# Attention by pairs of heads: values ahead of the transposes in each step

**Profile.** How to read it: one execution, slowest core, us unless ns; L and a number is a source line. 1 busy time by engine, 2 the same in 40 slices (tenths; PEclk the granted TensorE clock), 3 DMA queues, 4 the chain that set the end, 5 groups by cost and what they waited for, 6 DMA issues and landing times. The chain is left out here.

```text
span 4701.8 us, 68228 instructions
## 1 busy us (share of the span) xinstructions
PE 3282.2 (70%) x22190; PEld 2149.5 (46%) x22190; DVE 2698.6 (57%) x8554; ACT 1862.3 (40%) x5208; POOL 1020.1 (22%) x1244
## 2 busy tenths in 40 slices
PE   5776877566776776777576767667676676668666
PEld 3554455334544544544443444434444454445444
DVE  3655555135554564555456655556566677666766
ACT  1543455123331431433333323233354556455645
POOL 0433244031431342243100000000020222022202
PEclk9888888778887887888777878788787898888878
DMA  2000000210000000000000000000000000000000
GB/s 87 3 2 4 2 2 2 96 46 4 1 3 3 1 3 3 1 3 3 35 1 0 0 0 0 0 0 0 0 1 3 3 0 3 3 3 0 3 3 2
DMA packets 21294, 38.66 MB, mean 8 GB/s; under 512 B 2172, under 2 KB 16541, under 8 KB 19928
## 3 DMA queue, kind: packets, MB, share of 16 engines
q1 hardware_dynamic: 18792, 32.09, 2.0%
q0 software_dynamic: 2304, 4.37, 0.4%
HBM read 28.13 MB, written 8.68 MB: 8 GB/s over the span
## 5 line engine op out<-in xcount | busy, mean ns | idle before, releaser
L579 POOL TENSOR_TENSOR prob<-prob,rsum 128x512 f32<-128x512 f32 x512 | 522.2, 1041 | 835.0 <-DVE rsum L544 835.0
L472 PE MATMUL banks<-bigB,bigA 64*128 64x256 f32 (+1 forms) x3072 | 434.5, 407 | 109.5 <-ACT prob L596 79.3
L531 DVE TENSOR_REDUCE nmax<-banks 128x4 f32<-128x1024 f32 x256 | 312.6, 1224 | 178.1 <-PE banks L472 177.5
L500 PE MATMUL banks<-probT,bigC 128*64 128x256 f32 (+1 forms) x3072 | 396.8, 380 | 15.0 <-DVE bigA L549 15.0
L472 PEld LDWEIGHTS banks<-bigB,bigA 64*128 64x128 f32 x3072 | 266.9, 200 | 240.2 <-ACT prob L596 141.7
L486 PE MATMUL banks<-w_const,prob 64*128 64x64 f32 x5632 | 266.2, 234 | 98.7 <-ACT probT L609 50.1
L486 PEld LDWEIGHTS banks<-w_const,prob 64*128 64x128 f32 x5632 | 230.8, 146 | 216.5 <-POOL prob L579 145.5
L596 ACT ACTIVATE prob<-banks,nmax,tiny 128x256 f32<-128x256 f32 x512 | 284.4, 567 | 79.4 <-DVE nmax L538 78.7
L596 ACT ACTIVATE prob<-banks,nmax 128x256 f32<-128x256 f32 x512 | 238.6, 480 | 85.5 <-DVE nmax L531 83.0
L555 DVE COPY probT<-banks 128x512 f32<-128x512 f32 (+1 forms) x384 | 239.7, 624 | 16.1 <-PE banks L486 16.1
L500 PEld LDWEIGHTS banks<-probT,bigC 128*64 128x64 f32 x3072 | 192.7, 138 | 104.7 <-ACT probT L609 22.5
(11 more groups left out here) (369 smaller groups left out, 7046.3 us busy)
## 6 DMA issues: line engine op xcount, KB each, us to landing
home_l<-in_l1f SPq DMA_DIRECT2D x1, 2321.5 KB, 13.2
bigA<-in_l0f SPq DMA_DIRECT2D x4, 578.0 KB, 3.8
bigB<-in_l0f SPq DMA_DIRECT2D x4, 578.0 KB, 5.8
home_l<-in_l2f SPq DMA_DIRECT2D x1, 2312.0 KB, 9.9
home_l<-in_l1a SPq DMA_DIRECT2D x1, 2176.0 KB, 8.2
home_l0a<-in_l3a SPq DMA_DIRECT2D x1, 2120.0 KB, 9.6
home_l0a<-in_l0a SPq DMA_DIRECT2D x1, 2048.0 KB, 10.3
slots<-prob SPq DMA_DIRECT2D x2, 1024.0 KB, 6.8
```

The lines of the kernel that those rows point to most:

```text
L472: mm = nc.tensor.matmul(bank[2 * (i % 2) + e][:, qc * S:qc * S + keys[qc]], bigA[half(e), c, b * S + qc * P:b * S + qc * P + P], keys_of(c ...
L500: mm = nc.tensor.matmul(bank[6][half(e), q0:S], bigC[:, b * SC + kc, v_col(2 * c + e):v_col(2 * c + e) + HD], probT[:, i % 2, e, kc * S:kc ...
L531: reduced = dve.tensor_reduce(nmax[:, i, :, :], banks[:, 2 * (i % 2):2 * (i % 2) + 2, :] .rearrange("p e (q t) -> p e q t", q=SC), op=ALU. ...
L579: pool.tensor_tensor(v, v, rsum[:, i, e, :].unsqueeze(2).broadcast_to([P, SC, S]), ALU.mult)\
```

**Timings so far.**

| what | before |
|---|---|
| median of 3 runs | 4694.4 us |
| the profiled execution's own time | 4703.74 us |
| its span | 4701.8 us |
| mean granted TensorE clock | 0.828 |
| TensorE matmuls busy | 3282.2 us (70%) |
| VectorE busy | 2698.6 us (57%) |
| ScalarE busy | 1862.3 us (40%) |
| GpSimd busy | 1020.1 us (22%) |
| scores, L472 | 434.5 us busy, 3072 matmuls |
| transposes, L486 | 266.2 us busy, 5632 |
| values, L500 | 396.8 us busy, 3072 |
| copies by VectorE, L555 | 239.7 us busy, 384 |
| copies by ScalarE, L609 | 214.3 us busy, 384 |
| fetches by VectorE, L549 | 161.1 us busy, 384 |

**Task.**

```python
attn = jax.nn.softmax(jnp.einsum('bhqd,bhkd->bhqk', q, k) * ATTN_SCALE, axis=-1)
out = jnp.einsum('bhqk,bhkd->bhqd', attn, v)
```

**Patch.** In each step TensorE does the values of pair i-4 directly behind the scores of pair i, and the transposes of pair i-3 last. VectorE does its fetch of the values of pair i-4 ahead of its copy of the transposes of pair i-3. What each piece computes and what it waits for is unchanged.

```diff
                     for i in range(n_it + 4):
                         if i < n_it:
                             scores(i)
+                        if 0 <= i - 4 < n_it:
+                            values(i - 4)
                         if 0 <= i - 3 < n_it:
                             transposes(i - 3)
-                        if 0 <= i - 4 < n_it:
-                            values(i - 4)
...
                             row_max(i)
                         if 0 <= i - 1 < n_it:
                             invert(i - 1)
+                        if 0 <= i - 4 < n_it:
+                            take_out(i - 4)
                         if 0 <= i - 3 < n_it:
                             copy_out(i - 3)
-                        if 0 <= i - 4 < n_it:
-                            take_out(i - 4)
```

**Estimate beforehand.** In the steady part TensorE waits for ScalarE's copy; in causal calls VectorE has no idle time. Drains of 32 and 12 us plus 6 us for causal steps gave 4694.4 + 50 = 4744 us, range 4716 to 4766.

**After the run.** The kernel now needs 0.53% more time.

The changed kernel takes 4718.7 us (median of 5 runs, 4714.7 to 4724.6) against 4694.4 us (median of 5, 4693.2 to 4698.8) before: the ratio is 1.0053, with a 95% interval of 1.004 to 1.0066. It is slower by about 24 us, half a per cent.

What follows compares the result with a forecast made beforehand.

Steps and rivals of the forecast that it cites:

- The drain: End of each attention call, scores run out: exposed copies add about 2.0 us a call (32 us), 1.5 us a causal one (12 us).
- The 0.87 us of one exposed copy: Call's end: each of three transposes is followed by 0.07 us until the copy, 0.69 us copying, about 0.1 us to the values.
- the wait of 0.62 us for the fetch: Call's end before the change: idle time ahead of the last values, for the fetch; claimed to go.
- The causal steps: First layer's causal calls: VectorE's copy ends behind its fetch and values wait, 0.05 us a step, 128 steps, 6 us.
- The other steps: Steady part of an attention call: nearly neutral, values take over the wait for ScalarE's copy, next scores follow the same sum.
- the strongest way to the other side: 256 non-causal steps: VectorE and TensorE waste 0.1 us less each, outweighing drains if half the copies hide: 4690 us; chance faster 0.06.

Runs made afterwards that it cites:

- run 128: Not a follow-up run or kernel: the words say that the cycle is run 128 times outside of the causal calls.

**Why the prediction was right about the direction and twice too high in the size.**

**Main cause.** The kernel is slower because in the drain of each of the 24 attention calls, when there are no scores left, the copy of the transposes is no longer covered by other values: TensorE stands before the values three times in a call, 0.86 us each in the second and fourth layer and 0.73 us in the first. The last part of a call, from the last scores to the last fetch, went from 11.59 to 13.43 us in the second layer, and over all calls by 34 us. This is shown from both sides: with the order of before put back in the drain alone the kernel took 4682.2 us, some 36 us less than the changed kernel and 13 us less than before the change; with the new order in the drain alone it took 4734.0 us, 39 us more than before.

**The forecast as a whole.** It was 4744 us, 50 us more than before, in a range of 4716 to 4766; measured were 4718.7 us, 24 us more and less than 3 us inside the lower end. That it lies inside is in part luck, since a gain of 15 us stood in none of its terms.

**The drain, forecast at 2.0 us a call and 1.5 us a causal one, 44 us in all: right in mechanism, somewhat high in size.** The 0.87 us of one exposed copy was measured as 0.86 us in the second and fourth layer (0.73 us in the first, with its smaller copies), and the wait of 0.62 us for the fetch went, as forecast. Measured were 1.84 us in the second layer, 1.25 in the first, and 1.19 in the fourth (1.65 against those of its calls that ran at full clock), 34 us in all.

**The causal steps, forecast at 0.05 us each: right.** The forecast was that VectorE's copy, now behind its fetch, ends late enough for the values to wait. In 78 of the 80 middle steps of the first layer the values start about 0.10 us behind the end of the copy (0.72 us behind it before, as the median), and ten steps took 21.77 instead of 21.30 us. That the wait sets the whole of the difference is read from the trace, not tested by itself. The ground given, that VectorE has no idle time there, holds only roughly: it was busy in 20.2 of the 21.3 us, and TensorE, by its modelled ends, in all of them. The forecast of 6 us for all such steps compares with 3.8 us in the 80 middle ones.

**The other steps, forecast as neutral: this step failed.** The argument was that the wait for ScalarE's copy is followed by the same transposes and values, in whatever order, and so by the same sum. The sum is not the same: the time from ScalarE's copy to the next row maxima fell from 3.63 to 3.44 us, once in two steps, because what one kind of matmul costs depends on what stands beside it. Transposes held TensorE for 0.65 us when values came next and for 0.54 us when scores came next, values for 1.01 us either way, the scores released the row maxima after 1.23 instead of 1.28 us, and the first matmuls behind the copy started 0.65 instead of 0.69 us behind its start. The rest of the cycle kept its length: its whole turn fell from 5.86 to 5.67 us in the second layer and from 6.24 to 6.05 us in the fourth, as medians of all middle steps. In ten middle steps that is 0.95 us in both layers without a causal mask, 15 us over the 16 calls. The prediction had named a gain of 0.1 us a step in these layers, by the values and the fetch coming earlier, as the strongest way to the other side. The size came true in the middle steps, and it did not outweigh the drain; in the fourth layer the earlier fetch added nothing to it. TensorE's order alone and outside of the drain, with VectorE's left as it was, gave the gain in the fourth layer in full (30.29 us for ten steps, against 31.22 before and 30.27 with both), while the second layer lost it (29.66 us against 29.31 and 28.36), since its values then waited 0.32 us for the fetch.

The forms of the matmuls give a reason for the shorter hand-over. Scores and transposes use 64 rows of the array at a time (64\*128 in the profile), the values all 128 (128\*64). Behind the values the weight load of the scores starts with their first matmul, at 2229.87 us, after 0.39 us without a load; behind the transposes it starts at 2254.86 us, 0.05 us ahead of the first of the scores and before the transposes end (2254.37 + 0.71 = 2255.08 us). The ends of matmuls are modelled in the profile, so a small overlap shows little: the load at 2229.87 us, too, lies 0.07 us ahead of the modelled end of the values, against 0.22 us here. The Trainium skill, in "TensorE: Matmul & The Clock Gate", Part 3 (packing small matmuls), says that a weight load overlaps matmuls in flight only where the row groups differ; by that rule the loads of the scores can run under transposes and not under values. The trace agrees as far as its modelled ends allow, with 0.22 us of overlap against 0.07. That this overlap is the reason of the 0.11 us was argued from these rows, not tested by itself.

**The sum.** Forecast were +44 for the drains, +6 for the causal steps and 0 for the others. Measured were +34, +4 and -15, with +1 for the first five steps of the calls, which goes with the clock granted in them: +24 us.

**What to carry to other kernels.**

When the order inside a software pipeline is changed, the steps in the middle and the drain have to be priced apart: here the new order gains in the middle and loses more in the drain, and using it only while there are scores turned +24 us into -13 us. Look at what stands between a producer and its consumer when the longest stage has run out. A change of order on one engine also has to be followed by the engine that serves it with a single buffer: outside of the drain, TensorE's order without VectorE's cost 30 us against both together (4712.5 and 4682.2 us).

**What was not expected of the hardware.**

The time from one group of matmuls to the next depends on the pair of kinds, not only on the kind: 16 transposes took 0.65 us to the first of the values and 0.54 us to the first of the scores, at a granted clock of 1.00 in both. What stands ahead of them counts as well. In every other step of the second layer before the change the weight load of the transposes started 0.08 us ahead of their first matmul, and the values followed after 0.59 us; counted from that load it was 0.68 us, as in the other steps. To the scores it was 0.55 us, so counted. The difference is small, but it lies on a cycle that is run 128 times outside of the causal calls.
